# A hybrid eight-layer kernel: the per-sequence loop split into two, the last attention unrolled with its blocks overlapped

### Which function is being tuned?

```python
# per sequence, after the front layers; x is layer-normed first
q, k, v = heads(x @ w_qkv)                       # H=16, D=64
q, k = rope(q), rope(k)
scores = einsum('bhid,bhjd->bhij', q, k) * scale
kerple = -p * log1p(a * dist)
combined = concat([scores^T, kerple^T], -1)      # per (i, j): 2H values
hdn = gelu(combined @ w1 + b1)                   # 2H -> 2H
refined = hdn @ w2 + b2                          # 2H -> H
scores = scores + kerple + refined
weights = softmax(where(causal, scores, -inf))
x = x + (weights @ v) @ w_o
x = x + layernorm(x) @ W_adapted + b             # the last layer
```

### What was edited?

The one loop becomes two. The first runs the six front layers for each sequence and stores x to a DRAM tensor. The second is not a hardware loop: it is unrolled over 8 sequences x 4 blocks x 8 slots (a slot is two groups) on every engine, with semaphores that are never cleared. It loads x back into one of two buffers. Within a slot an engine's program holds work of several stages: mix and back of block ib, the scores of block ib+1 (spread over the slots), and in slots 1 to 3 the softmax, transposes, product with V and projection of block ib-1. In the last block's slots stand 11 of the 16 query/key rounds of the next sequence; the others, the next sequence's first scores and its values stand among the last block's softmax and product. The projection weights come in chunks of two buffers by GpSimd's DMAs. Four buffers of hidden values instead of two; tiles of the two phases share the same SBUF.

```diff
+    middle = nc.dram_tensor("between_the_phases", x.shape, F32, kind="Internal").ap()
...
+        SLOTS = [(b, ib, p) for b in range(B) for ib in range(TT) for p in range(PAIRS)]
...
+        def rounds_at(p, after):
+
+            return {(0, 0): [0], (0, 1): [1], (3, 1): [2], (4, 0): [3], (4, 1): [4], (5, 0): [5], (5, 1): [6], (6, 0): [7],
+                    (6, 1): [8], (7, 0): [9], (7, 1): [10]}.get((p, after), [])
+
+        def scores_at(ib, p, after):
+
+            if ib == 0:
+                return [2 * p + after] if p < 4 else []
+            return {(3, 1): [0], (4, 0): [1], (4, 1): [2], (5, 0): [3], (5, 1): [4], (6, 0): [5], (6, 1): [6], (7, 0): [7]}.get((p, after), [])
...
         def _(sp):
...
+                sp.dma_start(middle[bass.ds(b, 1)].rearrange("o (t p) d -> p (o t) d", p=P), X[:, :, :]).then_inc(middle_stored, 16)
...
+            def layout(b, ib):
+
+                sp.wait_ge(e_evac, group(b, ib, 16))
...
+                for g in range(GROUPS):
+                    sp.dma_start(mixed(ib, g, 0, n[g]),
+                                 raw_scores(ib)[QROWS * g:QROWS * (g + 1), :, 0:n[g]]).then_inc(e_dma[g // 4], 16)
...
         def _(act):
...
+            for b, ib, p in SLOTS:
+                if b and ib == 0 and p == 0:
+                    last_block(b - 1, True)
+                if ib and p == 2:
+                    outputs_to_sbuf(b, ib - 1, 0, 6)
+                if ib < 3:
+                    for pair in scores_at(ib, p, 0):
+                        raw_to_sbuf(b, ib + 1, pair)
...
+                if ib and p == 1:
+                    softmax(b, ib - 1)
+                for g in (2 * p, 2 * p + 1):
+                    gelu(b, ib, g)
...
         def _(pe):
...
+            def last_block(b, next_rounds):
+                back(b, 3, 14)
+                back(b, 3, 15)
+                for q in range(4):
+                    if next_rounds:
+                        pe.wait_ge(e_rope, 16 * (b + 1) + 11 + q)
+                        qk_round(b + 1, 11 + q)
...
+                    turn(b, 3, q, (0, 1, 2, 3))
+                if next_rounds:
...
+                    first_scores(b + 1)
+                for j in range(2):
+                    times_v(b, 3, j, j)
+                if next_rounds:
+                    values(b + 1)
...
+                project_out(b, 3, 5)
...
+            for b, ib, p in SLOTS:
+                st = stage(b, ib)
+                if b and ib == 0 and p == 0:
+                    last_block(b - 1, True)
...
+                for g in (2 * p, 2 * p + 1):
+                    mix(b, ib, g)
...
+                if ib < 3:
+                    for pair in scores_at(ib, p, 0):
...
+                        scores(b, ib + 1, pair)
...
+                if ib and p == 1:
...
+                    for q in range(4):
+                        turn(b, ib - 1, q, (6, 7))
+                if ib and p == 2:
+                    times_v(b, ib - 1, 0, 6)
+                if ib and p == 3:
+                    project_out(b, ib - 1, 6)
...
+                if p:
+                    back(b, ib, 2 * p - 2)
+                    back(b, ib, 2 * p - 1)
+                elif ib:
+                    back(b, ib - 1, 14)
+                    back(b, ib - 1, 15)
```

More of the change, by code:

```diff
@@ L195, in build @@
         c_qr, c_qi = t(2, T), t(2, T)
[L196 to L203, removed]
+        first.close()
+        sb = sb_in(second)
+        X2 = [sb(f"late_x{j}", (TT, D)) for j in range(2)]
+        late_xn = sb("late_x_normed", (TT, D))
@@ L334, in sequence @@
             def sequence(b, load_next):
[L336 to L373, removed]
+                sp.wait_ge(b_ones, 1)
+                for which, part, prod in SPREAD:
+                    sp.wait_ge(b_split, 3 * which + part + 1)
+                    spread(sp, 0, which, part, prod).then_inc(b_spread_even, 16)
@@ new lines, in sequence @@
+                for which, part, prod in SPREAD[POOL_SPREADS:]:
+                    spread(sp, 1, which, part, prod).then_inc(b_spread_odd, 16)
+                for ib in range(TT):
+                    sp.wait_ge(b_mTs, ib + 1)
+                    for a in range(2):
+                        at = 64 * a + B_ROWS
+                        sp.dma_start(b_qs[at:at + 3, :, P * ib:P * (ib + 1)],
+                                     b_maxT[24 * a:24 * a + 24, ib % 2, :]).then_inc(b_mrows[ib % 2], 16)
@@ L381, in sequence @@
                 for s in cleared:
-                    if last < 7 or s not in cleared_early:
-                        sp.sem_clear(s)
+                    sp.sem_clear(s)
                 sp.sem_inc(sequence_go, 1)
-            sp.sem_inc(out_stored, 1)
+            sp.sem_inc(middle_stored, 1)
             load_x(0)
             sp.dma_start(row_tile[:, :], rows[:, :]).then_inc(rows_loaded, 16)
-            for g in PARTS:
-                sp.dma_start(weight_tiles[g][:, :], weights_in[g][:, :]).then_inc(w_loaded[g], 16)
+            sp.dma_start(rows_late[:, 0:P], rows[:, 0:P]).then_inc(rows_late_loaded, 16)
@@ L428, in _ @@
                     ln(k)
-                if last >= 2:
-                    mixture(0, 3)
+                mixture(0, 3)
                 pool.wait_ge(x_shifted, 1)
@@ L437, in _ @@
                 pool.wait_ge(b_ones, 1)
[L438 to L445, removed]
@@ L488, in _ @@
-                if last >= 8:
-                    ln(9)
+                ln(4)
+                pool.wait_ge(tr_in, 4 * TT)
+                nc.gpsimd.memset(b_val[:, :, :, B_HD + 1:], 0.0)
+                nc.gpsimd.memset(b_val[:, :, :, B_HD:B_HD + 1], 1.0).then_inc(b_ones, 1)
+                for which, part, prod in SPREAD[:POOL_SPREADS]:
+                    pool.wait_ge(b_split, 3 * which + part + 1)
+                    spread(pool, 1, which, part, prod).then_inc(b_spread_pool, 16)
+                mixture(1, 5)
@@ new lines, in add_round @@
+            def add_round(b, i):
+                pool.wait_ge(e_rope, 16 * b + i + 1)
+                dst = (KT, QT)[i // 8]
+                c = (4, 5, 6, 7, 0, 1, 2, 3, 0, 1, 2, 3, 4, 5, 6, 7)[i]
+                if b and i == 0:
+                    pool.wait_ge(e_sc, 64 * b)
+                if b and i == 4:
+                    pool.wait_ge(e_pv, 2 * stage(b - 1, 3))
+                k = 2 * (i % 2)
+                nc.gpsimd.tensor_tensor(dst[:, c, :], rope_tmp[:, k, :], rope_tmp[:, k + 1, :], ALU.add).then_inc(e_add, 1)
@@ new lines, in zeros, with bias @@
+            def zeros(b, ib):
+                if ib >= 2:
+                    pool.wait_ge(e_tp, turned(b, ib - 1))
+                elif b:
+                    pool.wait_ge(e_tp, turned(b - 1, ib + 3))
+                for q in range(3):
+                    nc.gpsimd.memset(mixed_groups(ib)[:, 4 * q:4 * q + 4, width(ib, 4 * q):P * (ib + 1)], 0.0).then_inc(e_zero, 1)
+            def bias(b, ib, g):
+                w = width(ib, g)
+                pool.wait_ge(e_m1, group(b, ib, g) + 1)
+                f = mixed(ib, g, 0, w)
+                nc.gpsimd.tensor_tensor(f, f, e_bias_table[:, table_at(ib, g):table_at(ib, g) + w], ALU.add).then_inc(e_fk, 1)
@@ new lines, in store_out @@
+            def store_out(b):
+                pool.wait_ge(l_done, b + 1)
+                pool.dma_start(out[b].rearrange("(t p) d -> p t d", p=P), X2[b % 2][:, :, :]).then_inc(out_stored, 16)
+            pool.wait_ge(middle_stored, 16 * B + 1)
+            pool.dma_start(X2[0][:, :, :], middle[0].rearrange("(t p) d -> p t d", p=P)).then_inc(l_loaded, 16)
+            load_chunk(0, 0)
+            load_chunk(0, 1)
+            late_norm(0)
+            for i in range(16):
+                add_round(0, i)
+                if i in (3, 7, 11):
+                    load_chunk(0, i // 4 + 2)
@@ L494, in _ @@
+            late_norm(norm_out(B - 1))
+            store_out(B - 1)
         @block.scalar
@@ new lines, in raw_to_sbuf @@
+            def raw_to_sbuf(b, ib, pair, banks=(6, 7)):
+                if pair == 0 and ib == 0 and b:
+                    act.wait_ge(e_pv, 2 * stage(b - 1, 1) + 2)
+                if pair == 0 and ib in (1, 3):
+                    for q in range(4):
+                        act.wait_ge(e_dma[q], 64 * (stage(b, ib - 1) + 1))
+                if pair == 0 and ib == 2 and b:
+                    act.wait_ge(e_pv, 2 * stage(b - 1, 3) + 2)
+                w = P * (ib + 1)
+                for a in range(2):
+                    h = 2 * pair + a
+                    act.wait_ge(e_sc, group(b, ib, h) + 1)
+                    A(raw_scores(ib)[:, h, 0:w], PS[:, banks[a], 0:w], ACT.Copy, scale=E_SCALE).then_inc(e_evac, 1)
@@ new lines, in gelu, with exp_quarter @@
+            def gelu(b, ib, g):
+                n = group(b, ib, g)
+                act.wait_ge(e_hadd, n + 1)
+                hid = e_hidden[:, n % 4, :, 0:width(ib, g)]
+                A(hid, hid, ACT.Gelu).then_inc(e_gelu, 1)
+            def exp_quarter(b, ib, q):
```

(157 more changed lines are left out.)

724 lines of the change are left out of this document (403 added, 321 removed).

### What did one profiled run look like?

How to read it: one execution, slowest core, us unless ns; L and a number is a source line. 1 busy time by engine, 2 the same in 40 slices (tenths; PEclk the granted TensorE clock), 3 DMA queues, 4 the chain that set the end, 5 groups by cost and what they waited for, 6 DMA issues and landing times.

```text
span 5040.6 us, 55976 instructions
## 1 busy us (share of the span) xinstructions
PE 3758.0 (75%) x19640; PEld 2051.0 (41%) x19664; DVE 2361.4 (47%) x6344; ACT 1703.2 (34%) x3857; POOL 980.1 (19%) x1385
## 2 busy tenths in 40 slices
PE   4778767787677876678766787667876688766877
PEld 2434344343443434434344343443444434434334
DVE  3454534635346353464434644346443454444553
ACT  1224422245122441224412244123441235313353
POOL 1032210322103111032110321103211042110411
PEclk8777877779777797787867778678796787867888
DMA  2101200012000110002100021000210001100011
GB/s 91 14 0 30 42 26 14 0 33 39 26 14 0 39 34 26 14 1 41 31 26 14 1 41 31 26 14 1 41 33 24 14 6 36 33 27 10 6 36 33
DMA packets 94033, 121.90 MB, mean 24 GB/s; under 512 B 22049, under 2 KB 86561, under 8 KB 92322
## 3 DMA queue, kind: packets, MB, share of 16 engines
q1 hardware_dynamic: 89890, 112.72, 10.3%
q0 software_dynamic: 3840, 5.27, 0.6%
HBM read 31.57 MB, written 2.10 MB: 7 GB/s over the span
## 4 chain that ended last, share of the span: by engine, by line
PE 47%; DVE 13%; issue 12%; SPq 10%; ACT 8%; DMA 6%; POOL 3%; POOLq 0%; DVEq 0%; ACTq 0%
SPq L363 9%; PE banks L1403 4%; PE banks L1383 3%; PE banks L1419 3%; PE banks L1447 3%; PE banks L1195 3%; PE banks L1362 2%; PE banks L1363 2%; DMA arena<-mixed_scores 2%; PE banks L1189 2%; DMA e_values<-arena 2%; DMA mixed_scores<-arena 2%; PE banks L1248 2%; PE banks L1236 1%; PE banks L1104 1%
## 5 line engine op out<-in xcount | busy, mean ns | idle before, releaser
L656 ACT ACTIVATE e_hidden<-e_hidden 128x448 f32<-128x448 f32 (+15 forms) x512 | 334.8, 657 | 674.5 <-DVE e_hidden L1008 674.4
L416 POOL TENSOR_TENSOR rstd<-var_plus_eps,constants 128x4 f32<-128x4 f32 x80 | 81.5, 1019 | 2085.9 <-DVE var_plus_eps L766 2085.9
L1008 DVE TENSOR_TENSOR e_hidden<-banks,e_hidden_table 128x448 f32<-128x448 f32 (+15 forms) x512 | 367.7, 721 | 160.6 <-PE banks L1403 159.2
L1419 PE MATMUL banks<-e_hidden,weights_e 128*64 128x32 f32 (+15 forms) x2048 | 407.1, 485 | 45.1 <-ACT e_hidden L656 45.1
L486 POOL TENSOR_TENSOR arena<-arena,weights_e 128x160 f32<-128x160 f32 (+7 forms) x256 | 199.3, 780 | 844.2 <-PE banks L1403 844.2
L1403 PE MATMUL banks<-arena,weights_e 64*128 64x256 f32 (+7 forms) x1024 | 254.1, 584 | 126.2 <-DMA arena<-mixed_scores 118.1
L1104 PE MATMUL banks<-weights_a,x_normed 128*128 128x128 f32 x256 | 78.5, 454 | 285.4 <-DVE x_normed L770 285.4
L1048 DVE TENSOR_TENSOR x<-banks,x 128x128 f32<-128x128 f32 x32 | 9.3, 292 | 587.3 <-PE banks L1454 587.3
L905 DVE TENSOR_REDUCE row_max<-banks 128x1 f32<-128x512 f32 (+3 forms) x512 | 215.0, 485 | 129.7 <-PE banks L1221 127.1
L1219 PE MATMUL banks<-e_values,mixed_scores 128*128 128x128 bf16 (+3 forms) x488 | 149.0, 323 | 158.3 <-DMA e_values<-arena 150.4
L529 ACT ACTIVATE x_normed_feature<-banks 128x256 f32<-128x256 f32 x144 | 53.1, 380 | 620.4 <-PE banks L1104 613.5
(11 more groups left out here) (280 smaller groups left out, 7960.5 us busy)
## 6 DMA issues: line engine op xcount, KB each, us to landing
mixed_scores<-w_proj_dram SPq DMA_DIRECT2D x8, 2560.0 KB, 10.0
arena<-mixed_scores SPq DMA_DIRECT2D x32, 256.0 KB
arena<-mixed_scores SPq DMA_DIRECT2D x32, 240.0 KB
arena<-mixed_scores SPq DMA_DIRECT2D x32, 224.0 KB
arena<-mixed_scores SPq DMA_DIRECT2D x32, 208.0 KB
mixed_scores<-arena SPq DMA_DIRECT2D x32, 192.0 KB
mixed_scores<-arena SPq DMA_DIRECT2D x32, 176.0 KB
mixed_scores<-arena SPq DMA_DIRECT2D x80, 64.0 KB
```

The source lines that it names most:

```text
L656: A(hid, hid, ACT.Gelu).then_inc(e_gelu, 1)
L1008: V_.tensor_tensor(e_hidden[:, n % 2, :, 0:w], PS[:, k:k + 2, 0:w], e_hidden_table[:, :, at:at + w], ALU.add).then_inc(e_hadd, 1)
L1419: ins = mm(PS[at:at + 64, 6 + n % 2, 0:width(ib, g)], W["e_mix_back"][:, P * half + at:P * half + at + 64], e_hidden[:, n % 2, half, 0:wid ...
```

### What were the times without the change?

| what | value |
|---|---|
| time, median of 3 (range) | 5038.55 us (5036.85 to 5046.31) |
| the profiled execution: time / span | 5042.45 us / 5040.6 us |
| busy PE / PEld / DVE / ACT / POOL | 3758.0 / 2051.0 / 2361.4 / 1703.2 / 980.1 us |
| mean granted TensorE clock | 0.790 of full speed |
| chain that ended last, by engine | PE 47%, DVE 13%, issue 12%, SPq 10%, ACT 8%, DMA 6%, POOL 3% |
| largest line of that chain | SPq L363 (the issue of the re-laying DMAs) 9% |

### Did it help?

New time over old: 0.9673, so faster.

| | before | after |
|---|---|---|
| time, median | 5037.70 us (4 runs) | 4874.04 us (4870.42 to 4879.11, 4 runs) |
| ratio, 95% interval | | 0.9673 (0.9657 to 0.9690): faster |
| the profiled execution: time / span | 5042.45 / 5040.6 us | 4876.04 / 4874.2 us |
| mean granted TensorE clock | 0.790 | 0.783 |
| front layers of a sequence | 312.4 us | 313.8 us |

The account below looks back on a forecast made before the run. TensorE was taken to bound the mixed attention and last linear layer. About 240 us busy plus 32 idle make 272 per sequence, 38 less, 300 over eight; some 10 for loading, filling and draining: 4745 us, range 4580 to 4890.

Parts of the forecast that it names:

- The front layers stay as they are: Front layers of each sequence: unchanged; the change acts only on the 310 us per sequence of mixed attention and last linear layer.
- TensorE bounds the stage, and what can be won is its idle time: Mixed attention and last linear layer: TensorE busy for 250.6 of 310 us per sequence, about 59 us idle.
- About 30 of the 59 us of idle time remain: Mixed attention and last linear layer: overlapped work fills most TensorE gaps; about 30 of 59 us per sequence stay idle.
- Fewer gaps lift the granted clock by 8 to 10 us of TensorE time: Mixed attention and last linear layer: fewer gaps raise the granted clock, taking 8 to 10 us off TensorE time.
- Filling and draining cost some 10 us: Second phase: loading x back, filling the pipeline once and draining it add some 10 us.
- The sum: Mixed attention and last linear layer: about 240 + 32 = 272 us per sequence, 38 less, giving 4745 us in all.

### Why was the prediction right in its direction, and which steps missed?

The main cause of the 164 us: TensorE now does the head-mixing network's two matmul steps (mix, into the hidden values, and back, out of them) for two groups at a time (two mixes, then two backs) instead of one group, with four buffers of hidden values, so that it changes half as often between the two kinds. With only that order undone in the changed kernel, the time rose from 4874.0 to 5016.7 us, 143 of the 164 us back; with the same order, four buffers and VectorE's adds in pairs put into the kernel before, and none of the overlap, the time fell from 5045.4 to 4954.4 us, by 91. TensorE's busy time in these two steps was 864.7 us before, 680.2 after, and 838.2 with the order undone. The overlap without the order was worth 28 us, so the two by themselves make 119 of the 164; the other 45 come only with both together.

Point by point:

- **The front layers stay as they are.** Right: 313.8 us per sequence, 312.4 before.
- **TensorE bounds the stage, and what can be won is its idle time.** This is the step that failed. The prediction took 250.6 us of busy time per sequence as work that stays, apart from 8 to 10 us for the clock, and looked for the gain in 59 us of idle time. The opposite came: idle time stayed at 58.2 us, and busy time fell to 227.8. A part of the busy time was the end of one burst of matmuls that the next, of another kind, did not overlap (1.07 us for a mix of 480 columns by itself, 1.88 for two). The diff showed the two mixes and two backs in a row, and the prediction passed over them. The Trainium skill (Trainium Kernel Development and Optimization, Performance Expectations) warns of this reading: matmul busy time "is a bad metric for how close a kernel is to roofline, because matmuls are pipelined", and the busy time of weight loads is a better one. The trace agrees: weight loads took 130.7 us in the attention read before and 131.0 us per sequence after, while matmul busy time fell by 23 us.
- **About 30 of the 59 us of idle time remain.** Missed: nearly all of it remains, 58.2 us. The prediction named both waits that keep it, and rightly: the DMAs that re-lay the scores at the start of blocks 2 and 3 (the last two of the four blocks of query rows), and the softmax that stands before the next gelus. It took them too lightly, and did not add them up: four issues of about 2.5 us and a landing of 9.2, as it had read them, are 19 us for each of two block starts, 38 us, more than the 30 for all waits. Measured, the first quarter's DMAs hold TensorE for 10 to 14 us, twice per sequence: 191.8 us in all. The kernel before had waited 168.6 us for the same DMAs in 85 short waits, so the change gathered this wait at the block's start and did not shorten it. It stands there in full since TensorE's order puts the new block's first mixes ahead of the old block's last backs and transposes. With that order turned round the DMA waits were gone and the kernel took 4684.4 us, 190 less; with those DMAs cut to 32 columns, which leaves out most of the data, it took 4733.8. So the order of two pieces at the block's start held back what the overlap could give; with one group at a time, all of the overlap was worth 28 us.
- **Fewer gaps lift the granted clock by 8 to 10 us of TensorE time.** Missed: the clock in this stage was 0.83 to 0.85 after and 0.82 to 0.85 before. The gaps were about as long in sum, and the longest of them longer.
- **Filling and draining cost some 10 us.** Too small: 32 us.
- **The sum.** Forecast 272 us per sequence and 4745 us; measured 286.1 and 4874.0, inside the range near its upper end. The sum took 32 us of idle time where the text says about 30, which changes little. That the time lies inside the range is luck in good part: the two misses, hardly any idle time won and an unforeseen fall in busy time, cancelled in part, and 164 us came where some 290 were forecast.

That the cost of a burst is a change between two shapes of the array is the reading of the traces and not shown by itself: mix uses 64 rows and 128 columns of the array (64*128 in the rows), back 128 rows and 64 columns (128*64). The Trainium skill (TensorEngine Tiling (Array Packing), Key Properties) has a rule that fits: "Changing tiling mode (not just tile) drains the TensorE." The traces are in line with it, with 0.21 to 0.26 us saved per burst, but no run here kept one shape for both steps, so the cause of a burst's cost stays open.

### What carries over to other kernels?

When a pipelined loop alternates two kinds of matmul, let each turn do two groups of one kind, and give it first the buffers and the order of adds that this needs: the same bursts with two buffers and unpaired adds made the kernel before 1.7% slower (5131.8 us), with four and paired adds 1.8% faster (4954.4 us).
When stages are interleaved in in-order queues, look at each place where one stage's first transfer is awaited, and put the work that is ready ahead of it; here that order was worth more (190 us) than the whole change (164 us).
Read an engine's busy time as an upper bound of its work, above all in loops of short bursts.

### What did the runs show of the hardware?

A long wait costs more than its length. Windows of the kernel after around the 13.3 us wait at a block's start (stretch, length, busy time of PE, PEld, DVE, ACT, POOL, then PEclk, DMA share and GB/s):

```profile
3300.00:3314.00 14.00, 13.99 (x76) 5.58 (x72) 11.28 (x32) 10.36 (x19) 5.93 (x7) 1.00 0.01 2
3314.00:3327.50 13.50, 0.25 (x3) 0.01 (x1) 0.28 (x2) 1.29 (x3) 0.00 (x0) 0.66 0.42 71
3327.50:3331.00 3.50, 3.46 (x9) 1.57 (x10) 1.29 (x2) 0.60 (x1) 1.15 (x2) 0.50 0.45 81
3331.00:3336.50 5.50, 5.50 (x18) 1.78 (x17) 3.39 (x8) 4.98 (x12) 1.97 (x2) 0.92 0.42 82
```

The clock was at full speed while TensorE was busy, fell during the wait, and the first work behind it ran at 0.50, which is 1.2 of 2.4 GHz: the two mixes there took 3.14 us, and the next two of 416 columns, at 3336.5 us, 1.67 us. Behind all 16 long waits (10.1 to 13.9 us) the first two mixes ran at 0.50; at block 3 they took 3.14 or 3.15 us each time. So each long wait at block 3 adds about 1.5 us to itself, by the time of the same mixes at full clock.

With those DMAs cut to 32 columns the waits were 3.9 us in place of 10.2 at block 2, and 3.1 in place of 13.5 at block 3. So a quarter to two fifths of such a wait is not for the columns that were left out.
